# One bank more for projections and output, one less for scores, rows moved to the values' bank, and norms spread over units

**Profile.** The page is one execution under the profiler, slowest core; times in us unless marked ns, Lnnn a source line. Parts: engine busy times, 40 slices in busy tenths (PEclk is TensorE's granted clock), DMA queues, the critical chain, the costliest instruction groups (busy, mean ns, idle before and its releaser), DMA issues.

```text
span 2188.6 us, 38283 instructions
## 1 busy us (share of the span) xinstructions
PE 1861.2 (85%) x12142; PEld 1481.1 (68%) x12142; DVE 1570.2 (72%) x3685; ACT 1308.8 (60%) x3728; POOL 1212.5 (55%) x1299
## 2 busy tenths in 40 slices
PE   4889888998888998999899899999950999999980
PEld 3666666666665766776667676777650999999980
DVE  6867877786776687778777877777742577777755
ACT  2545555554555576777677767777731566667650
POOL 5523533332453587678767876766306565566645
PEclk9999999999999999999999999999975999999995
DMA  5000110000110000000001010000005455555523
GB/s 212 25 25 25 38 36 25 25 25 25 39 35 25 25 25 25 25 25 25 25 25 42 23 35 25 25 25 11 11 1 192 165 195 194 195 200 201 201 81 112
DMA packets 83269, 147.38 MB, mean 67 GB/s; under 512 B 4656, under 2 KB 60464, under 8 KB 82736
## 3 DMA queue, kind: packets, MB, share of 16 engines
q1 hardware_dynamic: 80048, 137.14, 18.3%
q0 software_dynamic: 3072, 8.39, 1.2%
HBM read 127.16 MB, written 18.35 MB: 66 GB/s over the span
## 4 chain that ended last, share of the span: by engine, by line
PE 65%; DVE 14%; ACT 8%; issue 7%; POOL 6%; DMA 0%; ACTq 0%; POOLq 0%; DVEq 0%
PE bank L763 6%; PE bank L768 6%; PE bank L753 6%; PE bank L739 5%; PE bank L743 4%; PE bank L856 4%; PE bank L858 4%; PE bank L857 4%; PE bank L781 3%; PE bank L704 3%; PE bank L782 3%; PE bank L783 3%; DVE probs L1144 3%; PE bank L705 3%; PE bank L706 3%
## 5 line engine op out<-in xcount | busy, mean ns | idle before, releaser
L958 ACT ACTIVATE probs<-bank,negmax 128x128 f32<-128x128 f32 (+3 forms) x768 | 412.0, 536 | 275.8 <-DVE negmax L1132 274.1
L1132 DVE TENSOR_REDUCE negmax<-bank 128x1 f32<-128x128 f32 (+3 forms) x768 | 364.8, 475 | 200.3 <-PE bank L745 199.8
L969 ACT ACTIVATE probsT<-bank 128x128 f32<-128x128 f32 (+3 forms) x768 | 343.1, 447 | 248.9 <-PE bank L753 242.5
L1144 DVE TENSOR_SCALAR probs<-probs,rinv 128x128 f32<-128x128 f32 (+3 forms) x768 | 468.5, 610 | 0.1
L753 PE MATMUL bank<-identity,probs 128*128 128x128 f32 x1920 | 344.2, 278 | 35.2 <-ACT probsT L969 20.8
L575 POOL TENSOR_TENSOR times_cos<-projected,cosT 128x512 f32<-128x512 f32 x80 | 109.4, 1368 | 357.3 <-ACT projected L935 357.0
L753 PEld LDWEIGHTS bank<-identity,probs 128*128 128x128 f32 x1920 | 208.3, 142 | 91.5 <-DVE probs L1144 44.0
L608 POOL TENSOR_TENSOR q_hl<-projected,ones 64x512 fp32r<-64x512 f32 x128 | 137.9, 1077 | 146.0 <-issue 137.2
L856 PE MATMUL bank<-slot_hi,w_hi 128*128 128x256 f32 x736 | 210.6, 286 | 2.0 <-DVE slot_lo L1297 2.0
L858 PE MATMUL bank<-slot_hi,w_lo 128*128 128x256 f32 x736 | 208.9, 284 | 0.0
L857 PE MATMUL bank<-slot_lo,w_hi 128*128 128x256 f32 x736 | 208.8, 284 | 0.0
(11 more groups left out here) (182 smaller groups left out, 5102.1 us busy)
## 6 DMA issues: line engine op xcount, KB each, us to landing
w_even<-w_in_dram SPq DMA_DIRECT2D x36, 1024.0 KB, 7.0
w_odd<-w_in_dram SPq DMA_DIRECT2D x33, 1024.0 KB, 7.0
w_qkv<-wa_in_dram SPq DMA_DIRECT2D x16, 768.0 KB, 4.4
w_qkv<-wb_in_dram SPq DMA_DIRECT2D x16, 768.0 KB, 4.3
w_o<-oa_in_dram SPq DMA_DIRECT2D x16, 512.0 KB, 3.7
w_o<-ob_in_dram SPq DMA_DIRECT2D x16, 512.0 KB, 3.8
slot_tok<-slot_rows SPq DMA_DIRECT2D x23, 256.0 KB, 9.5
slot_results<-result SPq DMA_DIRECT2D x23, 256.0 KB, 2.2
```

What stands on the lines that cost most here:

```text
L958: act.activation(probs[:, i, 0:w], score_bank[unit % N_SCORE][:, 0:w], ACT.Exp, bias=negmax[:, i:i + 1], accum_out=rowsum[:, i:i + 1]).the ...
L969: act.activation(probsT[:, j % 2, i, 0:q + 1, q * P:(q + 1) * P], turn_bank[unit % N_TURN][:, 0:(q + 1) * P].rearrange("p (k n) -> p k n", ...
L1132: dve.tensor_reduce(negmax[:, i:i + 1], score_bank[unit % N_SCORE][:, 0:(Q_ORDER[unit % QT] + 1) * P], AX_X, ALU.max, negate=True).then_in ...
L1144: dve.tensor_scalar(probs[:, i, 0:w], probs[:, i, 0:w], rinv[:, i:i + 1], None, ALU.mult)\
```

**Starting point.**

| | before |
|---|---|
| time of the profiled execution | 2190.33 us |
| its span | 2188.6 us |
| mean granted clock of TensorE | 0.947 of full speed |
| PE busy | 1861.2 us (85%) |
| DVE (VectorE) busy | 1570.2 us (72%) |
| ACT (ScalarE) busy | 1308.8 us (60%) |
| POOL (GpSimd) busy | 1212.5 us (55%) |

**Task.**

```python
x = x + _layernorm(_L0_attn_ref(_layernorm(x), ...))
x = x + _layernorm(_L0_ffn_ref(_layernorm(x), ...))
# _L0_attn_ref: h = rmsnorm(x); q, k, v = h @ w.T + b; rope(q), rope(k)
#   attn = softmax(q @ k.T * scale + causal mask); out = (attn @ v) @ o_project.T
# _L0_ffn_ref: h = x + attention(rmsnorm(x)); return h + moe(rmsnorm(h))
# moe: top 2 of 8 experts, down(relu(up) * gate), weighted sum
```

**Patch.** Score banks go from four to three, and projections and output use two banks in turn, each with a semaphore of its own. Turned rows go to o_bank, in one order with the values and the turn of v. The turn of v comes one unit earlier. The norm operations, which did the four tiles of a batch in one event, become one tile an event, at four units, and VectorE takes rows in the unit of their turn and not one later.

```diff
-N_SCORE = 4
+N_SCORE = 3
+N_X = 2
...
 OWN = (
     {0: [("project", 3, 0)], 1: [("split_o", 0, -1)], 2: [("project", T_V, 0)],
-     3: [("split_o", 1, -1), ("values", 2, -1)], 4: [("split_o", 2, -1), ("project", T_K, 1)],
-     6: [("turn_v", 0, 0), ("split_o", 3, -1), ("project", 0, 1)], 7: [("values", 3, -1)], 8: [("project", 1, 1)],
+     3: [("split_o", 1, -1), ("values", 2, -1)], 4: [("split_o", 2, -1), ("project", T_K, 1)], 5: [("turn_v", 0, 0)],
+     6: [("split_o", 3, -1), ("project", 0, 1)], 7: [("values", 3, -1)], 8: [("project", 1, 1)],
      10: [("output", 0, -1)], 11: [("values", 0, 0)], 12: [("output", 1, -1)], 14: [("project", 2, 1)],
      15: [("values", 1, 0)]},
     {0: [("project", 3, 0)], 2: [("project", T_V, 0)], 3: [("split_o", 0, -1)],
-     5: [("turn_v", 0, 0), ("split_o", 1, -1)], 6: [("split_o", 2, -1)], 7: [("split_o", 3, -1), ("values", 3, -1)],
+     4: [("turn_v", 0, 0)], 5: [("split_o", 1, -1)], 6: [("split_o", 2, -1)],
+     7: [("split_o", 3, -1), ("values", 3, -1)],
      9: [("project", T_K, 1)], 11: [("output", 0, -1)], 14: [("output", 1, -1)],
      15: [("values", 0, 0)], 17: [("project", 0, 1)], 21: [("project", 1, 1)], 23: [("values", 1, 0)],
      26: [("project", 2, 1)], 31: [("values", 2, 0)]},
...
-JOIN = {3: [("split_o", 0, -1), ("values", 2, -1)]}
-
-
-NORM_INPUT = (("norm_stats", 0, 8), ("norm_gather", 0, 9), ("norm_scale", 0, 9), ("norm_rows", 1, 8),
-              ("rows", 2, 4, 0), ("rows", 2, 8, 1))
-NORM_MIDDLE = (("add_stats", 0, 3), ("add_gather", 0, 4), ("add_scale", 0, 4), ("add_norm", 0, 6), ("add_rows", 0, 8),
-               ("norm_stats", 1, 1), ("norm_gather", 1, 2), ("norm_scale", 1, 2), ("norm_rows", 1, 6),
-               ("rows", 2, 4, 0), ("rows", 2, 8, 1), ("keep_rows", 2, 11))
-NORM_MIDDLE_B = (("add_stats", 0, 6), ("add_gather", 0, 7), ("add_scale", 0, 7), ("add_norm", 0, 10),
-                 ("add_rows", 0, 16), ("norm_stats", 1, 5), ("norm_gather", 1, 6), ("norm_scale", 1, 6),
-                 ("norm_rows", 1, 12), ("rows", 2, 5, 0), ("rows", 2, 19, 1), ("keep_rows", 2, 23))
+JOIN = {3: [("split_o", 0, -1), ("values", 2, -1)], 4: [], 5: [("split_o", 1, -1), ("turn_v", 0, 0)]}
+
+
+def spread(kind, step, units):
+
+    return tuple((kind, step, u, i) for i, u in enumerate(units))
+
+
+
+NORM_INPUT = (*spread("norm_stats", 0, (6, 7, 8, 9)), ("norm_gather", 0, 10), ("norm_scale", 0, 10),
+              *spread("norm_rows", 1, (6, 7, 8, 9)), ("rows", 2, 9, 0), ("rows", 2, 13, 1))
+NORM_MIDDLE = (*spread("add_stats", 0, (5, 6, 7, 8)), ("add_gather", 0, 9), ("add_scale", 0, 9),
+               *spread("add_norm", 0, (12, 13, 14, 15)), ("add_rows", 1, 1),
+               *spread("norm_stats", 1, (6, 7, 8, 9)), ("norm_gather", 1, 10), ("norm_scale", 1, 10),
+               *spread("norm_rows", 2, (1, 2, 3, 4)), ("rows", 2, 9, 0), ("rows", 2, 13, 1),
+               *spread("keep_rows", 3, (5, 6, 7, 8)))
+NORM_MIDDLE_B = (*spread("add_stats", 0, (8, 10, 11, 12)), ("add_gather", 0, 13), ("add_scale", 0, 13),
+                 *spread("add_norm", 0, (18, 20, 22, 24)), ("add_rows", 0, 28),
+                 *spread("norm_stats", 1, (8, 10, 11, 12)), ("norm_gather", 1, 13), ("norm_scale", 1, 13),
+                 *spread("norm_rows", 1, (19, 20, 22, 24)), ("rows", 2, 11, 0), ("rows", 2, 19, 1),
+                 *spread("keep_rows", 2, (24, 25, 27, 28)))
...
-X_NUMBER = in_order(("project", "output", "rows"), [("rows", 0, (0, False)), ("rows", 1, (0, False))]
-                    + [("project", t, 0) for t in FIRST_TILES])
-O_NUMBER = in_order(("values", "turn_v"), [])
-ROWS_NUMBER = in_order(("rows",), [("rows", 0, (0, False)), ("rows", 1, (0, False))])
+FIRST_ROWS = [("rows", k, (0, False)) for k in range(KT)]
+X_NUMBER = in_order(("project", "output"), [("project", t, 0) for t in FIRST_TILES])
+O_NUMBER = in_order(("values", "turn_v", "rows"), FIRST_ROWS)
+ROWS_NUMBER = in_order(("rows",), FIRST_ROWS)
...
-        score_bank, turn_bank, o_bank, x_bank = bank[0:4], bank[4:6], bank[6], bank[7]
+        score_bank, x_banks, turn_bank, o_bank = bank[0:3], (bank[3], bank[7]), bank[4:6], bank[6]
...
+        def emptied(number):
+
+            return x_bank_empty[number % N_X], number // N_X + 1
...
-                pe.wait_ge(x_bank_empty, X_NUMBER["project", t, step])
+                number = X_NUMBER["project", t, step]
+                x_bank = x_banks[number % N_X]
+                if number >= N_X:
+                    pe.wait_ge(*emptied(number - N_X))
+                if t == T_K and step % G == 0:
+                    pe.wait_ge(o_bank_empty, O_NUMBER["rows", KT - 1, (step % FIRST // G, layer(step) == 1)] + 1)
...
             def turn_rows(k, key):
-                number = X_NUMBER["rows", k, key]
-                pe.wait_ge(rows_ready, NORM_NUMBER[key] + 1)
+                number = O_NUMBER["rows", k, key]
+                pe.wait_ge(rows_ready, QT * (NORM_NUMBER[key] + 1))
                 if number:
-                    pe.wait_ge(x_bank_empty, number)
+                    pe.wait_ge(o_bank_empty, number)
                 for i in range(QT):
-                    mm = pe.transpose(x_bank[:, i * P:(i + 1) * P], htok[:, i, k * P:(k + 1) * P], identity[:, :])
+                    mm = pe.transpose(o_bank[:, i * P:(i + 1) * P], htok[:, i, k * P:(k + 1) * P], identity[:, :])
                 mm.then_inc(rows_turned, 1)
 
             def turn_v(step):
                 number = O_NUMBER["turn_v", 0, step]
-                pe.wait_ge(x_bank_empty, X_NUMBER["project", T_V, step] + 1)
+                pe.wait_ge(*emptied(X_NUMBER["project", T_V, step]))
...
-                pe.wait_ge(x_bank_empty, X_NUMBER["output", i, step])
+                number = X_NUMBER["output", i, step]
+                x_bank = x_banks[number % N_X]
+                pe.wait_ge(*emptied(number - N_X))
...
-            def scaled(dst, factor, shifts, src, b, done):
-                for i in range(b * QT, (b + 1) * QT):
-                    ins = act.activation(dst[:, i, :], src[:, i, :], ACT.Identity, scale=factor[:, i:i + 1],
-                                         bias=shifts[:, i:i + 1])
-                ins.then_inc(done, 1)
+            def scaled(dst, factor, shifts, src, i, done):
+                act.activation(dst[:, i, :], src[:, i, :], ACT.Identity, scale=factor[:, i:i + 1],
+                               bias=shifts[:, i:i + 1]).then_inc(done, 1)
...
+            def tile_stats(src, i):
+                dve.bn_stats(stats[:, i, :], src[:, i, :]).then_inc(stats_ready, 1)
+                measured[0] += 1
...
-            def norm_rows(key):
-                b = key[0]
+            def norm_rows(key, tile):
+                i = key[0] * QT + tile
                 dve.wait_ge(norm_scaled, NORM_NUMBER[key] + 1)
                 if NORM_NUMBER[key]:
                     dve.wait_ge(rows_turned, KT * NORM_NUMBER[key])
-                for i in batch(b):
-                    ins = dve.tensor_scalar(htok[:, i - b * QT, :], x[:, i, :], scale[:, i:i + 1], shift[:, i:i + 1],
-                                            ALU.mult, ALU.add)
-                ins.then_inc(rows_ready, 1)
+                dve.tensor_scalar(htok[:, tile, :], x[:, i, :], scale[:, i:i + 1], shift[:, i:i + 1],
+                                  ALU.mult, ALU.add).then_inc(rows_ready, 1)
...
-                    elif kind == "rows":
-                        take_rows(which, of)
...
-                        stats_of(x, batch(of[0]))
+                        tile_stats(x, of[0] * QT + which)
+                    elif kind == "rows":
+                        take_rows(which, of)
                     elif kind == "norm_gather":
+                        dve.wait_ge(stats_ready, measured[0])
                         gather(batch(of[0])).then_inc(norm_gathered, 1)
                     elif kind == "norm_rows":
-                        norm_rows(of)
+                        norm_rows(of, which)
```

More of the change, by code:

```diff
@@ L317, in program @@
         root_ready = sem("root_ready")
+        stats_ready = sem("stats_ready")
         norm_gathered = sem("norm_gathered")
@@ L336, in program @@
         proj_psum_ready = sem("proj_psum_ready")
-        x_bank_empty = sem("x_bank_empty")
+        x_bank_empty = [sem("x_bank_even_empty"), sem("x_bank_odd_empty")]
         cos_ready = sem("cos_ready")
@@ L468, in store_result @@
                              result[:, par, :, :]).then_inc(result_stored[par], 16)
-            sp.wait_ge(x_bank_empty, X_ALL)
+            for n in range(X_ALL - N_X, X_ALL):
+                sp.wait_ge(*emptied(n))
             sp.wait_ge(experts_ready, 1)
@@ L572, in take_projected @@
                 i = turn_number(step, t) % 2
-                pool.wait_ge(x_bank_empty, X_NUMBER["project", t, step] + 1)
+                pool.wait_ge(*emptied(X_NUMBER["project", t, step]))
                 if layer(step) == 0:
@@ L639, in _ @@
                         at = tiles_of(of[0])
```

(40 more changed lines are left out.)

**After the run.** The edit saved 2.5% of the run time.

The kernel after the change takes 2137.1 us (median of four runs, 2135.32 to 2141.31) against 2192.99 us before: 55.9 us less, a ratio of 0.9745 (95% interval 0.9725 to 0.9765).

What follows compares the result with a forecast made beforehand. TensorE, 85% busy, was taken to set the pace in both attention layers. Gains of 45 and 13 us less new waits of 16, 8 and 8 made 26 us less: 2168 us, from 2138 to 2196.

Steps and rivals of the forecast that it cites:

- the sum: Whole kernel: 45 + 13 - 16 - 8 - 8 = 26 us less, giving a predicted 2168 us.
- The 45 of 63.4 us: Bank shared by projections, output and turned rows: 45 of 63.4 us of TensorE waits removed by two banks and moving rows.
- The turn of v gains 13 us on values and loses 16 at the turn: Turn one unit earlier: half of values' 26.2 us wait saved; in layer 1 about 1 us added 16 times.
- The 26 us that was forecast: Whole kernel: net time saved after all gains and new waits, 26 us.
- shorter bursts: VectorE in the attention layers: norms spread over units shorten its bursts, easing exponentials' waits; no separate gain counted.
- Rows behind values cost 8 us: Values' bank: turned rows queue behind values there, a new wait of some 8 us.
- Three score banks cost 8 us: Scores, three banks instead of four: exponentials can stand 3.47 us behind VectorE, mostly covered by units in flight; 8 us charged.
- The feared 0.1 us on each of 768 units: Third score bank: late maxima hold it regularly, losing 77 us against 26 gained; half of that gives about 2206 us.

**Why the prediction was right in direction and wrong in size.**

The main cause of the 55.9 us is where events stand among the units of layer 1, more than the banks. The kernel before with units alone changed (turn of v, its transpose on TensorE, one unit earlier; norms and rows of layer 1 at the new units; tiles not spread; all banks as they were) took 2152.6 us, 39.9 us less than before, 71% of the gain. With the whole change except the new sharing of banks it took 2155.3 us, 39.6 us less than before in the same job; the sharing is worth the rest, 16 to 18 us. Most of that goes with turned rows leaving the queue of the single shared bank: with one bank for projections and output, three for scores instead of four, and rows in the values' bank, the kernel took 2139.1 us.

The step that failed is what the sum gave to the units: -3 us (13 less 16 for the turn of v, nothing for the norms' units), where the runs show about 40 us without any new bank. The banks, to which it gave 29 us (45 less 8 for rows and 8 for scores), brought 16 to 18. A wait in the list of waits was taken for time that is won when it goes, and what an event's place does to the stops behind it, and to the clock, was left out.

- **The 45 of 63.4 us that two banks in turn and the move of rows were to take away were too many.** The 63.4 us weren't most of TensorE's stops either: the same list has 172.8 us for both layers. The waits behind projections and rows did go (1.6 us left), but with the second bank alone taken away the kernel took 2139.1 us, 2.0 us more and within the spread of the runs. The projections' waits for earlier evictions came back as 21.0 us, and others shrank by as much: 71.9 us of TensorE's waits in layer 1 against 73.4. By the traces' releasers, these waits end with work of VectorE and ScalarE (low halves of values and rows, exponentials, evictions); here a TensorE that wasn't held at the shared bank was held at its next meeting with them. The Trainium skill (Perfetto Trace Analysis, Optimization Strategy) says that the same gap coming again and again can mean too little room for buffers in PSUM. Here the gaps came again in every step, and one bank more, without the rows, was worth no more than the noise.
- **"The turn of v gains 13 us on values and loses 16 at the turn" had the wrong sign.** With the turn put back to its old units, all else as after, the kernel took 2171.2 us: the move is worth 34.1 us there, and it won 14.4 us alone. Beside the rest of the change the stops don't cancel: values waited 36.8 us with the turn put back and not at all without, and the turn waited 16.1 and 34.2 us. In the kernel before they nearly do: layer 1's time without TensorE work fell from 97.9 to 96.7 us only, yet the layer became 14.4 us shorter (734.8 to 720.4), as TensorE's busy time fell from 636.9 to 623.7 us, at a granted clock of 0.97 where it was 0.95. So the stops aren't worth the same. By the record of the granted clock, the lower level began within 1.5 us of the end of 12 of the 14 stops of values with the turn put back (2.6 us most of them), and of 4 of the 15 stops of the turn after the change (2.1 us most of them).
- **The clock was left out of the sum.** TensorE's busy time in layer 1 fell by 24.7 us (636.9 to 612.2) for the same matmuls, as the granted clock rose from 0.95 to 0.97. By the record of the clock, 64.7 us of that busy time lay at the lower of its two levels (1.2 and 2.4 GHz) before, and 34.6 us after. At the lower level the same matmuls followed each other 1.8 to 2 times as far apart (0.43 us against 0.23 us in projections, 0.64 against 0.32 in values of 384 columns). By that, an estimate, 14 to 15 of the 24.7 us are the clock; what the other 10 us are, the runs don't show. The 26 us that was forecast is near the 28.4 us of stops that went, but by luck, as the sum's terms were wrong. In the kernel before, TensorE worked for 0.84 us of the three from 274 us, at a granted clock of 1.00, and the next three were granted 0.59, a mean over both levels. The Trainium skill (TensorE: Matmul & The Clock Gate, HAM oscillation) describes this for waits on DMA, which send the work after them back to half rate; here the trace shows it for a stop behind ScalarE.
- **The norms' units were given nothing.** The sum spoke only of shorter bursts. With four tiles joined again in one unit the kernel took 2147.5 us, and layer 1 ended no later (712.3 us against 713.9); the 10.4 us were lost in layer 2 (840.5 us against 829.4; 832.5 before the change). In layer 1 the unit decides: in the middle of the layer the steps in which VectorE scales the rows and takes the statistics lasted 44.3 and 44.4 us while these stood at unit 8, beside a projection, and 41.0 us, as the step without either, with them one unit later and still joined. With that, the output's wait for the low half of the values fell from 18.3 to 10.7 us, and the projections' wait for an earlier projection from 10.5 to 3.3 us.
- **"Rows behind values cost 8 us" was the right kind, too small.** Rows waited 12.9 us for the low half of the values to leave the bank. With rows in the two banks of projections and output, the kernel took 2121.0 us, 16 us less than with the change. So the second bank has a use, but not the one that this change gives it.
- **"Three score banks cost 8 us"**: scores waited 7.2 us in layer 1 and 12.6 us in layer 2, yet layer 2 became 3.1 us shorter. The feared 0.1 us on each of 768 units did not come. The third bank was not tried by itself.

What stays open: the parts don't add up (7.0 us for the rows' units and 14.4 us for the turn alone, 26.6 us together), so no single share can be given to each, and the units of the statistics were not parted from those of the scaling. The waits, busy times and clock of each kernel come from one profiled execution.

**What to carry to other kernels.**

In a kernel whose engines all run one interleaved order, try moving an event by one unit before adding a buffer: ask which instruction of another engine it will stand behind, and whether TensorE has work between the stop and the next use. A wait in the profile is a place and need not be a price: 21.0 us of waits at the shared bank were worth 2.0 us, while 12.9 us of rows behind values were worth 16. Take a buffer away alone and sum the waits again to see whether it was time or only moved. Where stops are frequent, also compare the busy time of the same matmuls: with the turn of v alone moved, 1.2 us less of stops came with 13.2 us less busy time.

**What the runs showed that was not expected.**

- Layer 1 became 53.1 us shorter for 28.4 us less time without TensorE work, 1.87 us for each; the rest is busy time, of which the clock is an estimated 14 to 15 us. With the turn put back the layer ended 31.4 us later (745.3 against 713.9 us).
- The granted clock and the time don't go strictly together: with one bank for projections and output the mean clock of layer 1 was 0.99 and with two 0.97, at nearly the same sum of waits (71.9 and 73.4 us), nearly the same busy time (610.8 and 612.2 us) and ends 1.5 us apart. Why the higher clock brought no less busy time, the runs don't show.
- The turn of v one unit earlier won 14.4 us with the old neighbours and 34.1 us with the new ones.
